# TensorE's order in attention: groups over four key tiles instead of two

**Profile.** How to read it: one execution, slowest core, us unless ns; L and a number is a source line. 1 busy time by engine, 2 the same in 40 slices (tenths; PEclk the granted TensorE clock), 3 DMA queues, 4 the chain that set the end, 5 groups by cost and what they waited for, 6 DMA issues and landing times. The chain is left out here.

```text
span 3057.4 us, 50335 instructions
## 1 busy us (share of the span) xinstructions
PE 2743.0 (90%) x17696; PEld 1276.1 (42%) x17696; DVE 1194.4 (39%) x2486; ACT 2347.0 (77%) x3171; POOL 361.9 (12%) x582
## 2 busy tenths in 40 slices
PE   5888878479999997799999977999999779999999
PEld 3677767333333333433333334333333253333333
DVE  8777778642222222522222226222222262222222
ACT  2577763258999895598999864998999739998998
POOL 0477754300000001000000010000000010000000
PEclk9999989789999998899999988999999989999999
DMA  3000004370303002803030017130400163304000
GB/s 114 4 0 0 0 33 168 133 153 1 53 3 52 1 15 70 181 11 53 1 53 1 15 45 190 28 53 1 53 1 8 49 176 44 48 6 53 1 8 22
DMA packets 74079, 145.40 MB, mean 48 GB/s; under 512 B 9744, under 2 KB 35600, under 8 KB 69136
## 3 DMA queue, kind: packets, MB, share of 16 engines
q1 hardware_dynamic: 73872, 142.63, 21.4%
HBM read 91.15 MB, written 51.45 MB: 47 GB/s over the span
## 5 line engine op out<-in xcount | busy, mean ns | idle before, releaser
L1113 ACT ACTIVATE att_probs<-att_s_ps 128x1024 f32<-128x1024 f32 x2048 | 1931.9, 1030 | 268.0 <-PE att_s_ps L1053 268.0
L1064 PE MATMUL att_pv_ps<-att_probs,values 128*17 128x512 f32 x8192 | 983.6, 598 | 0.0
L1148 DVE TENSOR_TENSOR att_biased<-att_x_ps,att_bpair 128x512 f32<-128x512 f32 x256 | 177.1, 692 | 1518.0 <-PE att_x_ps L1088 1518.0
L1053 PE MATMUL att_s_ps<-qst,kst 50*128 50x512 f32 x4096 | 757.3, 447 | 1.1 <-ACT att_probs L1113 1.1
L1053 PEld LDWEIGHTS att_s_ps<-qst,kst 50*128 50x128 f32 x4096 | 309.3, 186 | 626.0 <-ACT att_probs L1113 602.5
L1088 PE MATMUL att_x_ps<-att_wp,xt 128*128 128x512 f32 x1536 | 499.4, 433 | 12.9 <-DVE att_wp L1124 12.9
L1064 PEld LDWEIGHTS att_pv_ps<-att_probs,values 128*17 128x17 f32 x8192 | 187.9, 97 | 499.4 <-issue 334.6
L1088 PEld LDWEIGHTS att_x_ps<-att_wp,xt 128*128 128x128 f32 x1536 | 250.3, 189 | 223.9 <-issue 185.4
L325 PE MATMUL sweep_pred<-state,wr 128*128 128x128 f32 x2048 | 271.5, 287 | 53.9 <-DVE state L310 34.9
L325 PEld LDWEIGHTS sweep_pred<-state,wr 128*128 128x128 f32 x2048 | 246.8, 195 | 79.2 <-DVE state L310 58.7
L357 POOL TENSOR_TENSOR sweep_free<-sweep_kept,drive 128x128 f32<-128x128 f32 x512 | 255.5, 523 | 176.3 <-ACT sweep_kept L333 174.0
(11 more groups left out here) (143 smaller groups left out, 1146.8 us busy)
## 6 DMA issues: line engine op xcount, KB each, us to landing
pieces<-pr_piece SPq DMA_DIRECT2D x64, 512.0 KB, 3.1
qst<-pieces SPq DMA_DIRECT2D x72, 256.0 KB
kst<-pieces SPq DMA_DIRECT2D x72, 256.0 KB
xy<-in_x SPq DMA_DIRECT2D x16, 512.0 KB, 7.8
proj_x<-in_x SPq DMA_DIRECT2D x16, 512.0 KB, 4.9
x<-proj_x SPq DMA_DIRECT2D x16, 512.0 KB, 3.1
acc<-x SPq DMA_DIRECT2D x16, 512.0 KB, 5.9
att_wpair<-in_wexp SPq DMA_DIRECT2D x16, 512.0 KB, 25.2
```

The lines of the kernel that those rows point to most:

```text
L1053: ins = nc.tensor.matmul(s_ps[:, u % BANKS, h, :], kst[rows, g % 2, pair, kt * P:(kt + 1) * P], qst[rows, g % 2, pair, it * SPAN:(it + 1) ...
L1064: ins = nc.tensor.matmul(pv_ps[32 * h:32 * h + VC, :], values[:, kt, g * GH + h, :], probs[:, (2 * key + h // 2) % SLOTS_OF_PROBS, h % 2, ...
L1113: nc.scalar.activation(probs[:, u % SLOTS_OF_PROBS, :, :], s_ps[:, u % BANKS, :, :], ACT.Exp, scale=HD ** -0.5).then_inc(exp_done, 1)
L1148: nc.vector.tensor_tensor(biased[:], x_ps[:], bpair[:, g % 2, :], ALU.add).then_inc(x_taken, 1)
```

**Starting point.**

| what | before |
| --- | --- |
| time, median of 3 runs | 3047.28 us (3044.41 to 3047.55) |
| profiled execution: its own time, its span | 3059.09 us, 3057.4 us |
| TensorE matmuls busy | 2743.0 us (90%) |
| ScalarE busy | 2347.0 us (77%) |
| exponentials (L1113), busy and idle before them | 1931.9 us, 268.0 us |
| value products (L1064), busy | 983.6 us |
| scores (L1053), busy | 757.3 us |
| expert products (L1088), busy | 499.4 us |

**Computes.**

```python
def _L0_ffn_ref(x, W_qkv, b_qkv, W_gate, b_gate, W_experts, b_experts):
    NUM_HEADS = 16; TOP_K = 2                   # x: (4, 2048, 256), float32
    qkv = (x @ W_qkv + b_qkv).reshape(B, S, 3, H, hd)
    q, k, v = (qkv[:, :, 0], qkv[:, :, 1], qkv[:, :, 2])
    attn = jnp.einsum('bqhd,bkhd->bhqk', q, k) / jnp.sqrt(jnp.asarray(hd, x.dtype))
    attn = jax.nn.softmax(attn, axis=-1)
    attn_out = jnp.einsum('bhqk,bkhd->bqhd', attn, v).reshape(B, S, D)
    gate = jax.nn.softmax(x @ W_gate + b_gate, axis=-1)
    top_g, top_i = jax.lax.top_k(gate, TOP_K)
    combine = jnp.sum(jax.nn.one_hot(top_i, E, dtype=x.dtype) * top_g[..., None], axis=2)
    expert_out = jnp.einsum('bsd,edf->bsef', x, W_experts) + b_experts     # E = 8
    moe_out = jnp.einsum('bsef,bse->bsf', expert_out, combine)
    return attn_out + moe_out
```

**Change tried.** The loop steps by four key tiles instead of two. Scores still come one key tile at a time. Both halves of an expert tile now come in one place, after the second scores of the four; value products come in a group of two tiles, then one, then one.

```diff
-                for key in range(0, KEYS, 2):
+                for key in range(0, KEYS, 4):
                     scores(key)
                     if key % KT == 4 and key >= KT:
                         turn_back(key // KT - 1)
...
                         products(key - 1)
                     scores(key + 1)
                     experts(key // 2)
+                    experts(key // 2 + 1)
+                    scores(key + 2)
+                    products(key)
+                    scores(key + 3)
+                    products(key + 1)
                 products(KEYS - 2)
                 products(KEYS - 1)
                 turn_back(SPANS_OF_BATCH - 1)
```

**Predicted.** The prediction took TensorE's own order of work in attention as the bound. Terms of -17, -17 and about +20 us made -14 us as the likeliest case: 3033 us, range 3010 to 3054.

**Outcome.** New time over old: 0.9888, so faster.

| what | before | after |
| --- | --- | --- |
| time, median of 4 runs | 3047.41 us (3044.41 to 3059.55) | 3014.45 us (3011.94 to 3021.46) |
| ratio, 95% interval | | 0.9888 [0.9857, 0.992] |
| profiled execution, span | 3057.4 us | 3019.8 us |
| expert products (L1088), busy | 499.4 us | 432.1 us |
| value products (L1064), busy | 983.6 us | 1031.1 us |

The kernel became 33.0 us faster (3047.41 - 3014.45; the kernel before has one run more here than in the table ahead of the prediction). The work is the same, 50,335 instructions in both. The groups of the page after (line, engine, operation, count | busy us, mean ns | idle before) show the exchange: expert products hold TensorE for 67 us less, value products for 47 us more. TensorE's scores waited for exponentials for 1.1 us in all, as before; the first line here is that of the page before, for comparison.

The account below looks back on a forecast made before the run.

Parts of the forecast that it names:

- the trade of groups: Attention, four key tiles: one group of six expert products, one double and two single value groups, 5.41 for 5.48 us; -17 us.
- the transposes' wait: Transposes turning a span back no longer wait for VectorE to take the expert sums: 0.29 us, 60 times, -17 us.
- a new wait for ScalarE: Second half of each round: TensorE needs 3.28 us, ScalarE about 3.4; wait of 0.05 to 0.1 us, about +20 us.
- the strongest way to a slower kernel: Wait for ScalarE is 0.2 us in each of 256 rounds and expert products save nothing: 3067 us; slower given 0.16.

Follow-up runs that it names:

- the second profile of the changed kernel: The changed kernel with nothing altered, run again on the same chip as the version with the transposes right behind the expert sums: 3014.18 us, ratio 0.9896 to the kernel before.

**Why the prediction was right, and where a term of it was off.**

The forecast was 3033 us, 3010 to 3054, and faster at 0.66. Measured were 3014.45 us, 33.0 us less than before: the direction was right and the time inside the range, but in its lower part. Three terms made the sum: -17 us from the trade of groups, -17 us from the transposes' wait, +20 us from a new wait for ScalarE. The first two held, the third did not come; without it the same sum gives -34 us.

- **The main cause: one visit of TensorE to the experts in every four key tiles is traded for a cheaper one to the values, worth 18 to 20 us.** A visit is one group of like products in TensorE's order, and its price is the time that it takes beside the products. Both orders change the kind of product eight times in four key tiles. Six expert products in one group take 1.60 us and three take 0.90, so a further one costs about 0.233 and each visit about 0.20 us beside the products (0.90 - 3 x 0.233). A value tile alone takes 0.98 us and two take 1.84, so a tile costs 0.86 and a visit about 0.12 us. The trade saves 0.07 to 0.08 us a round: 8.13 to 8.14 us became 8.06, times 256 is about 18 to 20 us. With the expert products split into two groups again and all else as in the changed kernel, the round took 8.24 us and the kernel 3065.33 us, slower than before the change.
- **What a visit's price is made of stays open.** The Trainium skill ("TensorEngine Tiling (Array Packing)", section "Key Properties") says that changing the tiling mode, not just the tile, drains TensorE. The trace agrees so far that a visit has a price, 0.12 to 0.20 us, where scores in two row halves, values in four column groups and experts on the whole array follow each other. It does not show that a drain is what costs it. Where the price lies can be read: the last of six expert products starts at 1506.84 us and the weight load of the next scores 0.33 us later, while products inside the group stand 0.23 apart; another 0.10 us lies between the first and the second product of the group, which stand 0.33 apart. Inside the group the loads run beside the products ahead of them; before the first load of the expert group the loads stand idle for 0.36 us. Whether the drain or the order of the loads makes these pieces, no run here separates.
- **The transposes that turn a span back no longer wait for VectorE: 15 us.** They stood 0.95 us behind the scores because VectorE was still taking the expert sums (0.69 us) out of the same PSUM buffer; now they follow after 0.67 us, and the transposes' way to the value products is 0.03 us longer (0.59 instead of 0.56), which leaves 0.25 us in 60 spans. With the transposes set right behind the expert sums in the changed kernel, the wait came back 60 times, and the time rose from 3014.18 to 3029.13 us on the same chip. The forecast of 17 us left out the 0.03 and the 0.01 by which they still follow later than forecast.
- **The wait for ScalarE was the mis-sized term: +20 us forecast, next to nothing found.** The prediction set the time until the third exponential ends (about 3.4 us after the third scores start) against the time until the next first scores start (3.28), and took the difference as a wait. But the first pair of these matmuls wants a buffer that is free earlier; only the second wants this one. In the changed kernel the first scores start 3.29 us after the third, the weight loads of that group take 0.35 instead of 0.30 us, and its matmuls 0.74 instead of 0.73: 0.01 us a round, some 3 us in all. The page of the profile counts 1.1 us of waits of score products for exponentials in both kernels. The comparison should have been made for the pair that waits, whose loads come about 0.11 us and whose matmuls 0.33 us after the group's start.
- **The condition behind that term is real, only not reached.** With the last score group of each round moved behind both value tiles, so that two score groups stand next to each other, the second pair waited 0.65 us in every round and the kernel took 3167.83 us, against 3014.45.
- **The price put on the strongest way to a slower kernel does not come out of its terms.** It took a wait of 0.2 us in each round and no saving from the six expert products, and gave 3067 us. The wait alone is +51 us; six expert products at 2 x 0.90 instead of 1.61 us turn the trade from -17 to about +31; with -17 for the transposes this is about 3112 us. Neither condition came about. With the six products apart the kernel took 3065.33 us without such a wait.
- **The two causes account for nearly all of it.** From the start of attention in one batch to that in the next it was 621.9, 621.3 and 621.4 us before, and 612.75, 612.65 and 612.63 in the second profile of the changed kernel (611.8 to 614.1 in the first). By the second profile that is 8.7 to 9.1 us a batch less; 64 rounds at 0.07 to 0.08 and 15 spans at 0.25 make 8.2 to 8.9.

**What to carry to other kernels.**

Where a matmul engine without gaps is the bound, read each group's length from start to start for two group sizes: the slope is the work, the rest is the price of the visit, and visits to the dearest kind are the first candidates for merging. Then follow, for each engine behind it, the one instruction (not the group) that waits for a buffer; a group can start early without loss if only its later half wants the late buffer. Look also at what shares a buffer with the merged group: here 15 of the 33 us came from a wait that the merged group's new place removed.

**What the runs showed of the hardware that was not expected.**

- A visit costs by the kind of product, not only by its being a change: about 0.20 us for full-array products of 128 x 128 weights, about 0.12 us for value products in four column groups.
- A buffer that an exponential frees is used almost at once: with two score groups moved next to each other, the awaited exponential started at 1504.66 us, lasted about 1.03, and the weight load that waited for it began at 1505.74, about 0.05 us later.
- Exponentials that follow each other without a wait overlap: six of them, of 1.02 to 1.07 us each, take 5.61 us in the changed kernel (1499.65 us on its timeline), 0.92 from start to start ((5.61 - 1.03) / 5).
